# New orders for the first twelve iterations and the tail of a recurrent layer with mixture of experts

**Profiler page.** The page is one execution under the profiler, slowest core; times in us unless marked ns, Lnnn a source line. Parts: engine busy times, 40 slices in busy tenths (PEclk is TensorE's granted clock), DMA queues, the critical chain, the costliest instruction groups (busy, mean ns, idle before and its releaser), DMA issues. The chain is left out here.

```text
span 247.9 us, 9881 instructions; the slowest of 8 cores (247.4 to 247.9 us)
## 1 busy us (share of the span) xinstructions
PE 238.1 (96%) x2935; PEld 223.3 (90%) x2935; DVE 223.6 (90%) x1151; ACT 171.8 (69%) x713; POOL 190.5 (77%) x482
## 2 busy tenths in 40 slices
PE   7999999989999999999999999999999999999992
PEld 7779899879899999999999999899999999999792
DVE  2999876999899999999999999999989898989975
ACT  2368566647677777777877787777777777765492
POOL 4046868488789789979898899978997869694863
PEclk9999999999999999999999999999999999999998
DMA  6999910112132221322333213223131312220000
GB/s 148 264 316 332 333 73 3 21 24 45 24 45 55 46 56 23 56 48 57 42 32 71 44 36 46 54 45 57 29 59 36 71 30 56 48 56 0 15 12 21
DMA packets 32516, 17.52 MB, mean 71 GB/s; under 512 B 29008, under 2 KB 31056, under 8 KB 31568
## 3 DMA queue, kind: packets, MB, share of 16 engines
q1 hardware_dynamic: 32464, 16.89, 29.8%
HBM read 9.02 MB, written 1.05 MB: 41 GB/s over the span
## 5 line engine op out<-in xcount | busy, mean ns | idle before, releaser
L1871 PE MATMUL e_bank<-w_hi,xt 128*128 128x256 f16 x480 | 98.8, 273 | 0.0
L513 POOL TENSOR_TENSOR pair<-prod 128x256 f32<-128x256 f32 x62 | 45.0, 726 | 18.0 <-DVE prod L1237 16.3
L1871 PEld LDWEIGHTS e_bank<-w_hi,xt 128*128 128x128 f16 x480 | 49.3, 113 | 0.8
L710 ACT ACTIVATE xs<-x_all,shift,root 128x256 f32<-128x256 f32 x64 | 37.5, 592 | 9.2 <-DVE shift L1077 7.3
L1871 PE MATMUL e_bank<-w_lo,xt 128*128 128x256 f16 x240 | 42.8, 272 | 0.0
L1237 DVE TENSOR_TENSOR prod<-e_bank,gate 128x512 f32<-128x512 f32 x59 | 39.4, 668 | 0.6 <-PE e_bank L1871 0.5
L782 ACT ACTIVATE m<-power_bank 128x96 f32<-128x96 f32 x63 | 15.7, 250 | 29.4 <-PE power_bank L1756 29.4
L487 POOL TENSOR_TENSOR xs<-xs 128x256 f16<-128x256 f32 x52 | 35.1, 676 | 0.0
L1140 DVE TENSOR_TENSOR m<-gram_bank,masks 128x256 f32<-128x256 f32 x64 | 27.0, 421 | 4.2 <-PE gram_bank L1736 2.8
L1110 DVE BATCH_NORM_STATS2 stats<-x_all 128x6 f32<-128x256 f32 x64 | 25.6, 411 | 4.5 <-DMA x_all<-x_rows 4.5
L524 POOL TENSOR_TENSOR quad<-pair 128x128 f32<-128x128 f32 x60 | 27.2, 454 | 0.1
(11 more groups left out here) (188 smaller groups left out, 782.3 us busy)
## 6 DMA issues: line engine op xcount, KB each, us to landing
x_all<-x_rows SPq DMA_DIRECT2D x7, 1024.0 KB, 19.3
out_rows<-z_sum SPq DMA_DIRECT2D x15, 64.0 KB, 1.9
xt<-xs SPq DMA_TRANSPOSE x52, 2.4
x_all<-x_rows SPq DMA_DIRECT2D x2, 256.0 KB, 3.7
x_all<-x_rows SPq DMA_DIRECT2D x1, 512.0 KB, 6.9
w_raw<-experts SPq DMA_DIRECT2D x1, 512.0 KB, 8.2
bias_state<-small SPq DMA_DIRECT2D x1, 104.5 KB, 3.4
out_rows<-z_sum SPq DMA_DIRECT2D x2, 32.0 KB, 1.5
```

Of the source, the lines that this page charges most:

```text
L513: nc.gpsimd.tensor_tensor(pair[:, j % 3].rearrange("p e c -> p (e c)"), prod[:, j % 3, 0:half].rearrange("p e c -> p (e c)"), prod[:, j % ...
L710: nc.scalar.activation(xs[:, j % X_RING, :], x_all[:, j, :], ACT.Identity, bias=shift[:, j:j + 1], scale=rstd[:, j:j + 1]).then_inc(xn_rea ...
L1871: ins = nc.tensor.matmul(bank[:, own, :], x, w[:, own, :], start=(piece == 0), stop=(piece == PIECES - 1), skip_group_check=True)
```

**Timings so far.**

| | before |
|---|---|
| median of 3 runs | 249.72 us (249.67 to 250.28) |
| profiled execution: time, span | 249.65 us, 247.9 us |
| busy, share of span: TensorE, VectorE, GpSimd, ScalarE | 96%, 90%, 77%, 69% |
| 50 to 54 us, busy: TensorE, VectorE | 3.00, 3.69 us |
| 54 to 58 us, busy: TensorE, VectorE | 3.99, 4.00 us |
| 66 to 120 us, busy: TensorE, VectorE | 54.00, 52.84 us |
| 230 to 240 us, busy: TensorE, VectorE | 9.44, 8.46 us |
| 240 to 248 us, busy: TensorE, VectorE | 3.45, 5.38 us |

**Task.**

```python
# x: (8, 1024, 256); layer norm over the last axis, then two branches
xn = _layernorm(x)
v = einsum('bsd,ed->bse', xn, Wkv[d:, :]) + bkv[d:]
def step(W, inp):                      # branch 1: 1024 steps in series
    xt, vt = inp
    y = xt @ W.T
    err = y - vt
    gW = scale * (err.T @ xt)
    return (W - eta * gW, y)
# branch 2: 16 experts, the 6 most probable per token, gate = softmax renormalised
logits = xn @ router_w.T + router_b
for e in range(16):
    out = out + xn @ expert_w[e] * gate[:, e:e + 1]
x + s * silu(out)                      # s: the y of all steps
```

**Change tried.** The loops that wrote iterations 7 to 11 on all four compute engines are gone, and the hand-written lists of the iterations before them are replaced: the lists up to iteration 12 now stand call by call, in new orders. The lists behind the loop (iteration 63 and the drain) have new orders too. Each engine makes the same calls as before, with the same operands. The loop of iterations 12 to 62 keeps its order; only its conditions for earlier iterations are dropped. One wait of ScalarE (`zeros_ready`) moved into the first `squares_out`. The core of it:

```diff
 # TensorE, iteration 8 to the start of 9
-            for k in range(REORDERED, SETTLED):
-                    memory_half(k, 0)
-                    beside(k, 0)
-                    memory_half(k, 1)
...
+            memory_half(8, 0)
+            experts(2, 11)
+            fourth_sum(9)
+            fourth_power(9)
+            memory_half(8, 1)
+            product12(8)
+            experts(3, 0)
...
+            squares(10)
+            errors(8)
+            span_sum()
+            gram(11)
+            experts(3, 6)
+            experts(3, 7)
+            experts(3, 8)
+            gradient_half(8, 0)
+            experts(3, 9)
+            gradient_half(8, 1)
+            experts(3, 10)
+            product8(9)
+            experts(3, 11)
+            experts(4, 0)
+            experts(4, 1)
+            turned_squares(10)
+            memory_half(9, 0)
 # VectorE, iteration 8
-            for k in range(FIRST_ITER, SETTLED):
...
-                for j in fresh:
-                    mean_and_variance(j)
...
-                    update(k)
...
+            residual(8)
+            statistics(24)
+            statistics(25)
+            guesses(5)
+            sum_experts(1)
+            mean_and_variance(24)
+            replace(5)
+            third_factor(9)
+            top_logits(8)
+            replace(6)
+            update(8)
+            replace(7)
+            masked_gram(11)
+            span_exponent(0)
+            mean_and_variance(25)
 # TensorE, tail
-            for n in range(6):
-                memory_piece(CHUNKS - 1, n)
-            for piece in range(AHEAD, 8):
-                experts(CHUNKS - 6, piece)
-            errors(CHUNKS - 1)
...
+            experts(58, 2)
+            for n in range(4):
+                memory_piece(63, n)
...
+            experts(61, 0)
+            errors(63)
+            experts(61, 1)
+            experts(61, 2)
+            last_experts(0, 0)
...
 # ScalarE, tail
-            error_out(CHUNKS - 1)
-            exponent(G62)
+            exponent(16)
...
-            last_tanh(CHUNKS - 4)
-            tanh(G56)
+            tanh(14)
+            last_tanh(60)
+            error_out(63)
```

More of the change, by code:

```diff
@@ L597, in _ @@
             first_factor(6)
-            newton_step(4, 0)
             first_factor(7)
             low_part(8)
-            newton_step(4, 1)
+            newton_step(4, 0)
             low_part(9)
             unscaled_gates(0)
+            newton_step(4, 1)
+            first_factor(8)
             low_part(10)
-            first_factor(8)
+            newton_step(4, 2)
+            first_factor(9)
             pairs(0)
-            newton_step(4, 2)
+            pairs(1)
             quarters(0)
-            for k in range(FIRST_ITER, SETTLED):
[L610 to L639, removed]
@@ L641, in _ @@
-            for k in range(SETTLED, LAST_ITER):
+            low_part(11)
+            low_rows(12)
+            low_rows(13)
+            shift_logits(1)
+            quarters(1)
+            pairs(2)
+            first_factor(10)
+            newton_step(5, 0)
+            quarters(2)
+            newton_step(5, 1)
+            low_rows(14)
+            first_factor(11)
+            newton_step(5, 2)
+            pairs(3)
+            low_rows(15)
+            unscaled_gates(1)
+            quarters(3)
@@ L642, in _ @@
+            first_factor(12)
+            before_silu(0)
+            readout(0)
+            pairs(4)
+            quarters(4)
+            pairs(5)
+            low_values()
+            quarters(5)
+            first_factor(13)
+            low_rows(16)
+            for k in range(FLIP, LAST_ITER):
                 for g in group_after(k, MARKED):
@@ L676, in _ @@
                     quarters(k - GATE_LAG)
[L679 to L697, removed]
+            readout(13)
+            before_silu(13)
+            pairs(57)
+            shift_logits(16)
+            readout(14)
+            quarters(57)
+            readout(15)
+            product(13)
+            output(13)
+            pairs(58)
+            quarters(58)
+            pairs(59)
+            quarters(59)
+            pairs(60)
+            before_silu(14)
+            pairs(61)
+            readout(16)
+            product(14)
+            output(14)
         @block.scalar
@@ L946, in _ @@
-            for k in range(REORDERED, SETTLED):
-                if k > REORDERED:
-                    fourths_out(k + PROD4)
+            normalize(12)
+            product4_out(8)
+            error_out(7)
+            squares_out(9)
+            turned_high(11)
+            turned_full(11)
+            normalize(13)
+            turned_squares_out(9)
+            high_rows(12)
+            eighths_out(8)
+            high_rows(13)
+            fourths_out(9)
+            product4_out(9)
+            squares_out(10)
@@ new lines, in _ @@
+            error_out(8)
+            normalize(14)
+            normalize(15)
+            eighths_out(9)
+            exponent(1)
+            turned_squares_out(10)
+            high_rows(14)
+            fourths_out(10)
+            high_rows(15)
+            error_out(9)
+            span_op(0)
+            span_op(1)
+            span_op(2)
+            squares_out(11)
+            span_op(3)
+            product4_out(10)
+            span_op(4)
+            eighths_out(10)
+            turned_squares_out(11)
@@ new lines, in _ @@
+            normalize(16)
+            span_op(5)
+            fourths_out(11)
+            error_out(10)
+            high_rows(16)
+            product4_out(11)
+            squares_out(12)
+            turned_squares_out(12)
+            tanh(0)
+            eighths_out(11)
+            fourths_out(12)
+            span_op(6)
+            product4_out(12)
+            error_out(11)
+            squares_out(13)
+            eighths_out(12)
+            state_high(12)
+            normalize(17)
@@ L962, in _ @@
[L962 to L986, removed]
+                error_high(k)
                 if chunk(k + SQUARE):
@@ L1442, in _ @@
+            scaled_deviations(2)
+            third_factor(1)
+            masked_gram(3)
+            scale_op(0)
+            scale_op(1)
+            update(0)
+            mean_and_variance(11)
+            second_factor(2)
+            guesses(3)
+            mean_and_variance(12)
+            fourth_factor(1)
+            residual(1)
             scale_op(2)
-            newton_op(2, 8)
-            third_factor(1)
-            scaled_deviations(2)
             scale_op(3)
-            scale_op(4)
@@ L1477, in _ @@
             update(2)
+            scale_op(4)
             second_factor(4)
-            guesses(4)
+            fourth_factor(3)
+            mean_and_variance(15)
             residual(3)
-            fourth_factor(3)
+            masked_gram(6)
             top_logits(3)
-            masked_gram(6)
             mark(0)
             third_factor(4)
+            statistics(19)
+            statistics(20)
+            update(3)
             replace(0)
             replace(1)
+            fourth_factor(4)
@@ L1498, in _ @@
-            mean_and_variance(18)
+            mean_and_variance(20)
+            statistics(22)
+            mean_and_variance(21)
+            guesses(4)
+            update(4)
+            third_factor(5)
             choose(0)
-            third_factor(5)
+            fourth_factor(5)
             both_sums(0)
-            mean_and_variance(19)
-            mean_and_variance(20)
-            mean_and_variance(21)
+            masked_gram(7)
             denominator(0)
-            update(4)
@@ L1507, in _ @@
-            fourth_factor(5)
             residual(5)
-            top_logits(5)
-            masked_gram(7)
-            second_factor(6)
+            statistics(23)
             guarded_divisor(0)
             gate_factor(0)
+            gates(0)
+            top_logits(5)
+            second_factor(6)
+            update(5)
             one_over_denominator(0)
-            update(5)
             third_factor(6)
             residual(6)
-            gates(0)
+            masked_gram(8)
+            fourth_factor(6)
@@ L1519, in _ @@
+            second_factor(7)
+            third_factor(7)
+            gate_experts(0)
+            mean_and_variance(22)
+            mean_and_variance(23)
+            update(6)
+            span_maximum(0)
+            masked_gram(9)
+            span_maximum(1)
+            fourth_factor(7)
             top_logits(6)
+            second_factor(8)
+            residual(7)
+            gate_experts(1)
+            top_logits(7)
             weights_total(0)
-            masked_gram(8)
-            second_factor(7)
@@ L1585, in _ @@
-            for k in range(SETTLED, LAST_ITER):
+            mark(1)
+            update(7)
+            sum_experts(0)
+            third_factor(8)
+            masked_gram(10)
+            span_maximum(2)
+            replace(4)
+            gate_experts(2)
```

(294 more changed lines are left out.)

601 lines of the change are left out of this document (182 added, 419 removed).

**After the run.** Faster: a run takes 0.75% less time than it did.

| | before | after |
|---|---|---|
| median of 22 runs each | 249.75 us (249.34 to 251.75) | 248.32 us (246.74 to 274.3) |
| ratio, with 95% interval | | 0.9925 (0.9905 to 0.9944) |
| profiled execution: time, span of the slowest core | 249.65, 247.9 us | 249.04, 247.3 us |
| profiled execution: median span of the 8 cores | 247.65 us | 245.2 us |

The changed kernel is 0.75% faster.

The account below looks back on a forecast made before the run. TensorE's queue was taken to bound the kernel, held up in the warm-up; 1.75 + 0.5 + 0.35 = 2.6 us would take 249.7 to 247.1 us, 8 times in 10 between 245.2 and 249.6 us.

Parts of the forecast that it names:

- the sum of 2.6 us: Whole kernel: 1.75 us from chunk 8 to the loop, 0.5 us before 46 us and 0.35 us at the end.
- TensorE's queue bounds the kernel, and the loop passes its start on: From iteration 12 TensorE is full, so time its first matmul gains or loses passes on almost one for one.
- The waits from chunk 8 to the loop's start are 2.34 us, and three quarters of them, 1.75 us, come back: Iterations 8, 9 and 10 exceed gap-free iteration 11 by 1.18, 0.32 and 0.52 us; 0.32 us more idle before the loop.
- the largest hole: TensorE's 1.00 us wait for VectorE's state update, last in its iteration; the new order puts it ahead of other chunks' work.
- The 0.32 and 0.52 us of iterations 9 and 10: Warm-up: time these iterations take beyond iteration 11's 3.64 us, priced as holes within the 2.34 us.
- Before 46 us another 0.5 us: Early warm-up: waits are small and dispersed there; an estimated 0.5 us comes back.
- The tail gives half of two waits, 0.35 us: At the end: TensorE's 0.40 us before the last error product, VectorE's 0.25 us for a late tanh; half reaches the end.
- The clock: Warm-up: both versions issue the same 21 dummy matmuls by iteration 12, so no work goes, only holes can.
- The rival: VectorE, busy from 54 to 58 us: a result asked for too early stalls its queue and TensorE; 250.9 us, slower with 0.13.

**Why the prediction was right or wrong.**

The prediction said 247.1 us and faster; measured were 248.3 us against 249.75, ratio 0.9925. The direction held, and so did the sum of 2.6 us for cores at full clock, whose median span fell from 247.65 to 245.2 us. What made up the sum differed, and one cost was not in it.

**Main cause of the outcome.** The new orders fit each other on the four engines and shorten two places: the way from chunk 7 to chunk 12 from 21.70 to 19.86 us by their first state products (from 21.72 to 20.13 us by their error products), and the tail, from chunk 62's error product to VectorE's last operation, from 15.09 to 14.33 us. In the first place it is a gain of the lists together: with VectorE's new list alone the kernel took 253.4 us, with all new lists but VectorE's 257.5 us, both slower than the 249.9 us of the kernel before beside them. Against it stands a low clock on one core or more in 14 of 21 executions; in the profiled one it is a fall to 1.2 GHz at about 12 us. The seven executions without a low core took 247.04 us (median, 246.74 to 247.12); seven whose lowest mean clock was 0.993 took 248.31, and seven with one at 0.986 took 249.31 us. That is the 1.2 us between forecast and measurement: the cost that the prediction lacked. With four dummy matmuls put back, in two kernels, no core of 56 was low and seven executions took 247.04 to 248.03 us, median 247.57. Part of the 1.2 us did not come back there, as in some of them a core was late at full clock.

**TensorE's queue bounds the kernel, and the loop passes its start on.** Right. From the error product of chunk 12 to that of chunk 62 it is 165.4 us (medians) before and after, and TensorE is busy for 54.00 of the 54 us from 66 to 120.

**The waits from chunk 8 to the loop's start are 2.34 us, and three quarters of them, 1.75 us, come back.** The size was met: on core 0 the error products of chunks 8 and 12 are 15.67 us apart instead of 17.36, 1.69 us less. The mechanism was not. The step that failed is that the largest hole, 1.00 us of TensorE waiting for the state update of chunk 8, was set by where that call stood on VectorE. Moved earlier by itself, it removed that wait and gained nothing: 21.7 us from chunk 7 to 12 as before, 249.7 us. The calls it had overtaken then stood ahead of the next residual, and the following chunks took 1.16 us more. The hole showed where the chain happened to wait, not what would shorten it. In the changed kernel its place does count: put back, with the call behind it, by some 0.8 us of VectorE's work, it cost 0.9 to 1.5 us. And VectorE's list alone, which takes 1.8 us of its work out of these chunks, did not do it either. Nor were all other terms holes. The 0.32 and 0.52 us of iterations 9 and 10 are only their length beyond that of iteration 11; TensorE's records fill them (busy for 3.95 of 3.96 and 4.16 of 4.16 us). From chunk 7 to the loop's start the idle time of TensorE's records on core 0 fell from 1.46 to 0.25 us, 1.21 of the 1.83 us; the other 0.62 us are matmuls whose records stand closer together. Which pairing of calls matters most within the new orders stays open, and TensorE's new list without the others' was not tried.

**Before 46 us another 0.5 us.** Wrong. By the first state products chunks 0 to 7 take 30.1 to 30.3 us instead of 29.9, and core 0's error product of chunk 8 comes 35.80 us after its first state product of chunk 0 instead of 35.47: a loss of 0.2 to 0.3 us. VectorE does 1.2 us more work between 24 and 42 us than before, work that the new order takes out of the later chunks. That this is the reason for the loss was not tried.

**The tail gives half of two waits, 0.35 us.** Too small, and by waits that are not the main ones. (Half of 0.65 us is 0.33.) The tail gave 0.76 us, and with the new tail alone the cores at full clock ended at 246.3 instead of 247.3 us. The two waits counted, 0.40 us of TensorE before the last error product and 0.25 us of VectorE for a late tanh, both fell away. But VectorE, busy for 13.24 of the tail's 15.07 us, had also waited 0.46 and 0.86 us for expert products; after the change its longest wait is 0.31 us, and it is busy for 13.30 of 14.35 us. So the whole gain is idle time of VectorE, most of it in waits that the sum left out. How it divides among the moved calls was not tried.

**The sum of 2.6 us.** Forecast were 2.25 us for the warm-up and 0.35 us for the tail. By the error products it was 1.4 us up to chunk 12, nothing in the loop and 0.76 us in the tail. Another 0.3 us lies behind VectorE's last operation, which was 2.24 us before the end of core 0's span and is now 1.91 us before it. Together this is about the 2.45 us by which the median spans of the cores fell. The errors of the terms cancelled, which is luck.

**The clock.** The prediction counted dummy matmuls (21 before and after) and took them for neutral. It did not ask where they stood. Three instead of seven ahead of the first gram product left 0.48 us idle there, and with 1.16 us of idle ahead of it a core was busy for 2.36 of 4 us when its clock fell. With the four put back, the low clock was seen in 1 of 136 cores instead of 22 of 168, at no cost; with the four taken from the kernel before, in 16 of 80 instead of 10 of 336. This agrees with the Trainium skill, "TensorE: Matmul & The Clock Gate", section "What's actually happening": the throttled state is the default, and activity lifts it. Its table there has the two states that the traces show, 1.2 and 2.4 GHz.

**The rival**, a queue that asks for a result before its producer is there, did not come about in the changed kernel. It is just what happened with VectorE's new list alone and with all new lists but VectorE's.

**What to carry to other kernels.**

Where several in-order queues exchange results every microsecond, a wait names a place, not a cause: price it by what its removal lets the next link do, and change the queues together. Count dummy matmuls by the hole that each fills, not by their number, and read the granted clock on every core of every execution: here 22 low cores in 168 set the time of two thirds of the executions. Cut the span at events that recur on every core: the stretch from chunk 7 to 12 repeats to 0.03 us, where whole times differ by 1 us and more. Choose an event that the change does not move within its iteration: by the first state products the loop seemed to lose 0.2 to 0.4 us, by the error products nothing.

**What the runs showed of the hardware.**

- A few holes are enough for the clock to fall: on core 1 none was longer than 1.16 us from 8 us on. The fall from 2.4 to 1.2 GHz lasted from about 11.6 to 18.4 us on core 1 and cost 2.4 us. Core 1 was busy for 2.36 of the 4 us from 8 to 12; core 0 and core 7 of the same execution kept 2.4 GHz with 2.48 and 2.43. In the kernel before with four dummy matmuls fewer, core 7 kept it too, with 2.35 us busy and holes of 1.14 and 0.51 us. So such holes make the fall likelier and do not decide it on a given core.
- Seven dummy matmuls ahead of the first gram product do not exclude it. With VectorE's new order alone, core 2 had a first hole of 1.89 us, TensorE was busy for 2.11 us from 8 to 12 us, and the granted clock was 0.50 from 12 to 14 us.
- It can fall later as well. With all new orders but VectorE's, core 0 had TensorE busy for 4.52 of 6 us from 56 to 62 us and then ran at 0.52 and 0.63 of full rate from 62 to 70 us; its span was 256.7 us against 252.7 of core 3.
- Beside it there are late cores at full clock: 1.0 to 2.0 us longer, 19 of 271 in two sets of runs of the kernel before, and none of 55 in a third. In a trace of such a core, with the four more dummy matmuls in the changed kernel (span 246.1 instead of 244.9 us), everything from the first rows on is 1.2 us late, and VectorE's waits in the first 12 us name the load of the rows and that of state and bias (below; on core 3 of the same execution, span 244.4 us, they are 3.6 and 0 us). That the loads are the cause in all late cores was not tested.

```profile
DVE stats L1106 <- DMA x_all<-x_rows: 4.0, 1, 4.0
DVE neg_g L1022 <- DMA bias_state<-small: 1.1, 1, 1.1
```
